# Attention B of a hybrid block: the turned stacks of its projections one to two tiles later, the keys laid out twice, entry and exit in another order

## The chip, the cores and the metric

The kernel runs on one core of a Trainium2 chip. The core has five engines that run beside each other: PE multiplies matrices, DVE and ACT work element by element and can read PE's results, POOL works element by element on the on-chip memory alone, and SP issues transfers. Each takes its own instructions in the order in which they are written; between engines semaphores hold an instruction back until another has finished. The metric is the device time of one execution in microseconds, the median of several runs.

## The reference

Four stages add to a stream `x` of 2 x 512 tokens and 512 columns: attention A (quantised weights), a mixture of eight low-rank experts, attention B, and the experts again. The change touches attention B only:

```
q = (resid @ Wq).reshape(B, T, N_HEADS, D_HEAD)...          # 32 heads of 16 columns
k = (resid @ Wk).reshape(B, T, N_KV_HEADS, D_HEAD)...       # 8 heads, each shared by 4 q heads
v = (resid @ Wv).reshape(B, T, N_KV_HEADS, D_HEAD)...
q = q * cos + _rotate_half(q) * sin
k = k * cos + _rotate_half(k) * sin
att = einsum('bhgqd,bhkd->bhgqk', qg, k) / sqrt(D_HEAD), causal
ctx = einsum('bhgqk,bhkd->bhgqd', softmax(att), v)
out = ctx @ Wo                                              # x = x + out
```

## The kernel before

All work on attention B goes by tiles of 128 tokens, eight of them (`NT`; `ST` = 4 belong to each of the two batches). Values are kept as a high and a low float16 half, so each projection is three matmuls for each of four blocks of 128 input columns.

**Projection, tile t.** PE makes q of the tile (`wide(..., "b_q")`, bank t % 2) and then k and v (`"b_kv"`, bank 5 or 6). DVE multiplies q by cosine and sine (the rotation, lines 1850 and 1851, `rope_products`), POOL adds the two products (line 642), ACT writes the high half twice into `q_stack` (line 924, `stack_high`), and POOL subtracts it for the low half (line 649; for the last tile DVE does this, line 1889). The keys go the same way into `k_stack`: DVE rotates, POOL adds (644), ACT makes the high half (928), DVE the low half (1859, `kv_low`), which stands in DVE's order ahead of the rotation of the next tile's q. A head then has 64 columns, 16 for each product of a high or low half of q with a high or low half of k.

**Turned stacks.** The scores need these columns on the partitions, so PE multiplies each 128 x 128 piece by a unit matrix (line 1267, `stack_t`). A unit is four pieces, one bank of PSUM: four units of q and one of k for a tile, through banks 2 and 7 by turns. ACT copies units 0 and 1 and DVE units 2 and 3 into `qt_b`; the key unit is copied by ACT in four copies of 64 partitions (line 952), since each key head must lie in both halves of the partitions of `kt_b`. Before, the units of tile t - 1 stand behind the q projection, behind the k/v projection and behind the transposes of LayerNorm's output (line 996, `ln_t`) of tile t.

**The quads.** The softmax runs over 16 quads of heads (`SETS`; even ones are batch 0, odd ones batch 1). For each, PE computes six score blocks (`b_scores(quad, half, i)`, lines 1310 and 1295; block i covers i + 1 key tiles) into two pairs of banks, DVE takes the row maxima (`b_max`: line 1918, or 1915 and 1916 for the split block i = 2) and frees the pair, POOL splits the maxima into three bfloat16 terms (665 to 673), PE turns them (1322, `b_turn_max`), DVE copies them (1925, `b_max_out`), and PE computes the scores again with the keys on the partitions, less the maxima (`b_keys`, five steps, lines 1329, 1334, 1295). ACT takes their exponentials (746, 750), PE multiplies with v (1386, `b_pv`), ACT copies the result out (756), PE turns it back (1396, `b_ctx_turn`) and DVE divides by the row sums (1900, 1902, `b_ctx`). The score blocks and turns take two pairs of banks by turns, in the order of the table `B_STEPS`: step n is issued when the maxima of step n - 2 have been read. In the loop of quads the work of three quads is mixed; `b_pv` lags by one quad.

**Exit.** For each tile PE turns B's output (line 1191, `turn`), ACT makes the high half (886, `m_high`), DVE the low one (1789, `m_low`), PE does the output projection (`second(..., "b_o")`) and DVE adds it to `x` (1795).

What sets the order is the order of the calls, written out by hand for each engine.

## Time and profile before

| | us |
|---|---|
| runs (3): median, lowest, highest | 1044.24, 1041.33, 1045.87 |
| the profiled execution: its time, its span | 1044.38, 1042.5 |
| PE busy, DVE busy, ACT busy, POOL busy in the span | 965.8, 804.2, 620.6, 580.4 |
| projections of B (first q matmul to the last tile's rotation) | 752.2 to 802.3 |
| entry: to the first copy of turned maxima | 802.3 to 820.8 |
| quads, one every 8.4 | 820.8 to 957 |
| exit: to the second output projection | 957 to 967.9 |

Times in the trace are counted from the span's start. PE's busy time counts matmuls by their modelled ends, which overlap; the distance from one start to the next is what a matmul costs in a row of them. The clock in a windows row is the mean over the stretch of two levels, 1.0 for 2.4 GHz and 0.5 for 1.2 GHz.

### The profile page before, as it was taken

Reading aid. Unit: us, or ns where it says so; the run is one execution under the profiler, and the core shown is the slowest. Engines: PE = TensorE matmul, PEld = TensorE weight load, DVE = VectorE, ACT = ScalarE, POOL = GpSimd, SP = SyncE. Lnnn points to the kernel's source line nnn. Section 1 sums busy time; section 2 is a strip of 40 time slices with the busy share of each in tenths; the row PEclk is TensorE's granted clock in tenths of the full one; section 3 lists DMA queues with packets and bytes.
Section 4 is the critical chain, followed back from the end, with each engine's and each line's share of the span. In section 5 each row is a group of like instructions: output and inputs, shape, how many; then the busy total and the mean of one; then the engine's idle time right before and its main releaser. Section 6 shows DMA issues by size and latency. Waiting matters only on the chain.

```text
span 1042.5 us, 21597 instructions
## 1 busy us (share of the span) xinstructions
PE 965.8 (93%) x7715; PEld 533.3 (51%) x7715; DVE 804.2 (77%) x1869; ACT 620.6 (60%) x1362; POOL 580.4 (56%) x570
## 2 busy tenths in 40 slices
PE   3698999999999999999999999689987799998998
PEld 1244555555555555555555555345555455554554
DVE  5877887887887887887887888767867888882744
ACT  2267666666666666666666655444377488886131
POOL 3768876876886876876876873143655011110111
PEclk9989999999999999999999999899999699999999
DMA  8164475374475374475374374400000000000002
GB/s 288 48 194 123 87 198 132 76 197 131 77 197 131 76 197 131 77 191 133 81 197 131 77 158 137 91 1 2 1 1 2 1 2 3 3 2 2 1 1 81
DMA packets 179895, 95.48 MB, mean 92 GB/s; under 512 B 168032, under 2 KB 168544, under 8 KB 175200
## 3 DMA queue, kind: packets, MB, share of 16 engines
q1 hardware_dynamic: 170016, 49.64, 22.1%
q10 hardware_dynamic: 9792, 44.59, 13.2%
q8 instruction: 66, 1.08, 0.4%
q14 instruction: 21, 0.17, 0.1%
HBM read 50.17 MB, written 2.10 MB: 50 GB/s over the span
## 4 chain that ended last, share of the span: by engine, by line
PE 74%; DVE 9%; POOL 5%; ACT 5%; issue 5%; DMA 1%; SPq 0%; ACTq 0%; DVEq 0%; POOLq 0%
PE bank L986 14%; PE bank L987 14%; PE bank L988 14%; PE bank L1386 4%; PE bank L1073 3%; PE bank L1075 3%; PE bank L1074 3%; PE bank L1093 3%; PE bank L1095 3%; PE bank L1094 3%; PE bank L1329 2%; PE bank L1310 2%; PE bank L1334 2%; PE bank L1295 1%; DVE bank L1584 1%
## 5 line engine op out<-in xcount | busy, mean ns | idle before, releaser
L501 POOL TENSOR_TENSOR rt<-rt 128x512 f32<-128x512 f32 x80 | 101.1, 1267 | 137.9 <-DVE rt L1569 137.9
L1601 DVE SCALAR_TENSOR_TENSOR bw_hi<-bank,rden,bw_hi 128x128 f16<-128x128 f32 (+3 forms) x256 | 123.3, 544 | 61.4 <-ACT bw_hi L765 61.4
L734 ACT ACTIVATE bank<-bank,shift,c_score 128x128 f32<-128x128 f32 (+3 forms) x256 | 147.3, 605 | 2.1
L1584 DVE CUSTOM_DVE_ANT_0 bank<-bank,mask_w 128x512 f32<-128x512 f32 (+3 forms) x256 | 118.1, 520 | 21.6 <-PE bank L1075 21.3
L765 ACT ACTIVATE bw_hi<-bank,rden 128x128 f16<-128x128 f32 (+3 forms) x256 | 114.5, 536 | 25.3 <-DVE rden L1594 25.2
L729 ACT ACTIVATE shift<-smax,c_score 128x4 f32<-128x4 f32 x64 | 19.0, 297 | 163.4 <-DVE smax L1584 163.4
L986 PE MATMUL bank<-xt,wq_hi 128*128 128x512 f16 x256 | 99.2, 387 | 2.2 <-DVE rt L1569 1.8
L746 ACT ACTIVATE pt<-bank,c_score_b 128x512 f32<-128x512 f32 x128 | 81.1, 686 | 29.7 <-PE bank L1295 29.7
L987 PE MATMUL bank<-xt,wq_hi 128*128 128x512 f16 x256 | 98.7, 385 | 0.0
L988 PE MATMUL bank<-xt,wq_lo 128*128 128x512 f16 x256 | 98.5, 385 | 0.0
L986 PE MATMUL bank<-wo_hi,arena 128*128 128x512 f16 x256 | 97.5, 381 | 0.6 <-DVE x L1613 0.6
L987 PE MATMUL bank<-wo_lo,arena 128*128 128x512 f16 x256 | 97.5, 381 | 0.0
L988 PE MATMUL bank<-wo_hi,arena 128*128 128x512 f16 x256 | 97.3, 380 | 0.0
L508 POOL TENSOR_TENSOR arena<-rt,arena 128x512 f16<-128x512 f32 x80 | 92.3, 1158 | 6.5 <-ACT arena L718 5.7
L1073 PE MATMUL bank<-arena 128*128 128x512 f16 (+3 forms) x256 | 74.4, 303 | 16.3 <-DVE bw_hi L1601 8.8
L1093 PE MATMUL bank<-bw_lo,arena 128*128 128x512 f16 (+3 forms) x256 | 77.2, 302 | 7.5 <-DMA bw_lo<-bw_hi 7.1
L1074 PE MATMUL bank<-arena 128*128 128x512 f16 (+3 forms) x256 | 77.7, 303 | 0.0
L1094 PE MATMUL bank<-bw_lo,arena 128*128 128x512 f16 (+3 forms) x256 | 77.3, 302 | 0.0
L1075 PE MATMUL bank<-arena 128*128 128x512 f16 (+3 forms) x256 | 74.9, 304 | 0.0
L1095 PE MATMUL bank<-bw_lo,arena 128*128 128x512 f16 (+3 forms) x256 | 74.0, 302 | 0.0
L1918 DVE TENSOR_REDUCE smax_b<-bank 128x2 f32<-128x1024 f32 (+1 forms) x64 | 58.8, 954 | 17.6 <-PE bank L1295 17.4
L1567 DVE TENSOR_TENSOR rt<-bank,sin_a 64x512 f32<-64x512 f32 x80 | 55.5, 693 | 20.4 <-PE bank L988 18.6
(234 smaller groups left out, 2619.6 us busy)
## 6 DMA issues: line engine op xcount, KB each, us to landing
qcode<-in_q_codes ACTq DMA_DIRECT2D x8, 1024.0 KB, 5.0
qscale<-in_q_scales ACTq DMA_DIRECT2D x8, 1024.0 KB, 8.0
ocode<-in_o_codes ACTq DMA_DIRECT2D x7, 1024.0 KB, 4.9
oscale<-in_o_scales ACTq DMA_DIRECT2D x7, 1024.0 KB, 8.8
kvcode<-in_k_codes ACTq DMA_DIRECT2D x8, 256.0 KB, 8.7
kvcode<-in_v_codes ACTq DMA_DIRECT2D x8, 256.0 KB, 9.0
kvscale<-in_k_scales ACTq DMA_DIRECT2D x8, 256.0 KB, 8.9
kvscale<-in_v_scales ACTq DMA_DIRECT2D x8, 256.0 KB, 9.2
```

The source lines that it names most:

```text
L734: act.activation(a_rows(i, s), a_rows(i, s), ACT.Exp, bias=shift[:, s % 2, c:c + 1], scale=c_score[:, 0:1], accum_out=bank[3][:, SUMS_AT + ...
L765: act.activation(p_row[:, s % 2, HI_AT[i]:HI_AT[i] + P_STEP * i + 1:P_STEP], turned_back(i, s), ACT.Copy, scale=rden[:, s % 2, c:c + 1]).t ...
L986: pe.matmul(out_ap, a_hi, b_hi, start=(k == 0), stop=False)
L987: pe.matmul(out_ap, a_hi, b_lo, start=False, stop=False)
L988: return pe.matmul(out_ap, a_lo, b_hi, start=False, stop=(stop and k == n - 1))
L1073: pe.matmul(o_ap, q_hi[:, s, qs], k_hi[:, b, 0:w], start=True, stop=False)
L1074: pe.matmul(o_ap, q_hi[:, s, qs], k_lo[:, b, 0:w], start=False, stop=False)
L1075: mm = pe.matmul(o_ap, q_lo[:, s, qs], k_hi[:, b, 0:w], start=False, stop=True)
L1093: pe.matmul(o_ap, v_hi[:, b, vs], hi, start=(kt == 0), stop=False)
L1094: pe.matmul(o_ap, v_hi[:, b, vs], lo, start=False, stop=False)
L1584: dve.tensor_tensor_reduce(bank[bk][:, o:o + (i + 1) * P], bank[bk][:, o:o + (i + 1) * P], mask_w[:, S - (i + 1) * P:S], 1.0, LOWEST, ALU. ...
L1601: dve.scalar_tensor_tensor(out=p_row[:, s % 2, LO_AT[i]:LO_AT[i] + P_STEP * i + 1:P_STEP], in0=turned_back(i, s), scalar=rden[:, s % 2, c: ...
```

## The change

- **Turned stacks.** There are six units for a tile: four of q, two of k. Units 0 and 1 of a tile are turned behind the k/v projection of the next tile, units 2 and 3 behind the first quarter of the q projection two tiles later, the two key units behind its third quarter. LayerNorm's transposes move to between q and k/v projections, and DVE's and ACT's LayerNorm steps with them. For the last two tiles the units go through banks 4 and 7 and ACT copies all six.
- **Keys twice.** `k_stack` has 128 columns for a key head (each half four times), so a turned piece is one key head in both halves of the partitions. ACT's four copies of 64 partitions become two of 128. ACT's high key half and DVE's low one are 512 columns wide and not 256. In `q_stack` the order of the halves is high, high, low, low and in `k_stack` high, low by turns.
- **Last tile.** Its low q half is POOL's too.
- **Entry.** The score blocks of quad 0 are written between the units of tiles 6 and 7; of quad 1 the table has only four blocks ahead of the loop, and the first turned maxima come after the first of these and not after all four.
- **Exit.** Tiles 0 and 1 of B's output are turned ahead of the last quad's `b_pv`, the first output projection stands behind it and ahead of the last `b_ctx_turn`; ACT's and DVE's halves move likewise.

DVE in the projection tiles, two tiles before the stage's last. `rq` and `rk` are the rotated q and k, `xt` LayerNorm's output turned, `xn` before it is turned, `qt_b` the copies of turned units; the line of `kv_low` is that with `k_stack`. Before:

```order
L1482 SCALAR_TENSOR_TENSOR xt<-bank,xt 128x4x128
L1477 TENSOR_SCALAR xn<-x,mv,rstd 128x512
L1859 TENSOR_TENSOR k_stack<-rk,k_stack 128x8x32
L1850 TENSOR_TENSOR rq<-bank,sin_b 128x32x8 x2
L1851 TENSOR_TENSOR rq<-bank,cos_b 128x512
L1850 TENSOR_TENSOR rk<-bank,sin_b 128x8x8 x2
L1851 TENSOR_TENSOR rk<-bank,cos_b 128x128
L1866 CAST qt_b<-bank 128x4x128 x2
```

Now:

```order
L1503 SCALAR_TENSOR_TENSOR xt<-bank,xt 128x4x128
L1871 TENSOR_TENSOR rk<-bank,sin_b 128x8x8 x2
L1872 TENSOR_TENSOR rk<-bank,cos_b 128x128
L1498 TENSOR_SCALAR xn<-x,mv,rstd 128x512
L1887 CAST qt_b<-bank 128x4x128 x2
L1880 TENSOR_TENSOR k_stack<-rk,k_stack 128x32x16
L1871 TENSOR_TENSOR rq<-bank,sin_b 128x32x8 x2
L1872 TENSOR_TENSOR rq<-bank,cos_b 128x512
```

LayerNorm's low half (`xt`) now stands between the rotations of q and k and its normalisation (`xn`) ahead of the copies; the keys' low half still stands right ahead of the q rotation.

PE at the entry. `k_stack` and `q_stack` rows are units (x8 is two, x4 of k before is one), `kt_b,qt_b` rows are score blocks with `sel` the masks. Before, from the last units of tile 6:

```order
L1267 MATMUL bank<-ident_h,q_stack 128x128 x8
L1267 MATMUL bank<-ident_h,k_stack 128x128 x4
L1310 MATMUL bank<-kt_b,qt_b 128x512 x2
L1295 MATMUL bank<-sel 128x64 x4
L1267 MATMUL bank<-ident_h,q_stack 128x128 x16
L1267 MATMUL bank<-ident_h,k_stack 128x128 x4
L1310 MATMUL bank<-kt_b,qt_b 128x384 x2
L1295 MATMUL bank<-sel 128x64 x4
L1310 MATMUL bank<-kt_b,qt_b 128x128 x2
L1295 MATMUL bank<-sel 128x64 x4
L1310 MATMUL bank<-kt_b,qt_b 128x256 x2
```

Now, from the last part of the third block of quad 0:

```order
L1317 MATMUL bank<-kt_b,qt_b 128x256 x2
L1302 MATMUL bank<-sel 128x64 x4
L1272 MATMUL bank<-ident_h,k_stack 128x128 x8
L1317 MATMUL bank<-kt_b,qt_b 128x512 x2
L1302 MATMUL bank<-sel 128x64 x4
L1272 MATMUL bank<-ident_h,q_stack 128x128 x8
L1317 MATMUL bank<-kt_b,qt_b 128x384 x2
L1302 MATMUL bank<-sel 128x64 x4
L1317 MATMUL bank<-kt_b,qt_b 128x128 x2
L1302 MATMUL bank<-sel 128x64 x4
L1272 MATMUL bank<-ident_h,q_stack 128x128 x8
L1272 MATMUL bank<-ident_h,k_stack 128x128 x8
```

All five units of tile 7 stood behind the first block; now they are two, then four, each behind another block, and the keys of tile 6 come in between too.

DVE at the entry. `smax_b` rows are the maxima. Before, from the last tile's key rotation:

```order
L1850 TENSOR_TENSOR rk<-bank,sin_b 128x8x8 x2
L1851 TENSOR_TENSOR rk<-bank,cos_b 128x128
L1866 CAST qt_b<-bank 128x4x128 x2
L1889 TENSOR_TENSOR q_stack<-rq,q_stack 128x64x16
L1859 TENSOR_TENSOR k_stack<-rk,k_stack 128x8x32
L1866 CAST qt_b<-bank 128x4x128 x2
L1918 TENSOR_REDUCE smax_b<-bank 128x2
L1915 TENSOR_REDUCE smax_b<-bank 128x2
L1916 TENSOR_REDUCE smax_b<-bank 128x2
```

Now, from the same place:

```order
L1871 TENSOR_TENSOR rk<-bank,sin_b 128x8x8 x2
L1872 TENSOR_TENSOR rk<-bank,cos_b 128x128
L1931 TENSOR_REDUCE smax_b<-bank 128x2
L1880 TENSOR_TENSOR k_stack<-rk,k_stack 128x32x16
L1928 TENSOR_REDUCE smax_b<-bank 128x2
L1929 TENSOR_REDUCE smax_b<-bank 128x2
L1931 TENSOR_REDUCE smax_b<-bank 128x2 x2
L1928 TENSOR_REDUCE smax_b<-bank 128x2
L1929 TENSOR_REDUCE smax_b<-bank 128x2
```

The low q half (line 1889) and all copies of turned units are gone from between; the keys' low half stands behind the first maximum.

PE at the exit. `pt,bv` is the product with v, `ident,ctx_t` a turn of its result, `ident,ctx_b` a turn of B's output, `bw_hi,mt_hi` the output projection. Before:

```order
L1396 MATMUL bank<-ident,ctx_t 128x128 x4
L1386 MATMUL bank<-pt,bv 32x512 x4
L1386 MATMUL bank<-pt,bv 32x384 x4
L1386 MATMUL bank<-pt,bv 32x256 x4
L1386 MATMUL bank<-pt,bv 32x128 x4
L1396 MATMUL bank<-ident,ctx_t 128x128 x4
L1191 MATMUL bank<-ident,ctx_b 128x128 x8
L986 MATMUL bank<-bw_hi,mt_hi 128x512
L987 MATMUL bank<-bw_lo,mt_hi 128x512
L988 MATMUL bank<-bw_hi,mt_lo 128x512
```

Now:

```order
L1413 MATMUL bank<-ident,ctx_t 128x128 x4
L1197 MATMUL bank<-ident,ctx_b 128x128 x8
L1403 MATMUL bank<-pt,bv 32x512 x4
L1403 MATMUL bank<-pt,bv 32x384 x4
L1403 MATMUL bank<-pt,bv 32x256 x4
L1403 MATMUL bank<-pt,bv 32x128 x4
L992 MATMUL bank<-bw_hi,mt_hi 128x512
L993 MATMUL bank<-bw_lo,mt_hi 128x512
L994 MATMUL bank<-bw_hi,mt_lo 128x512
```

The two turns of B's output went ahead of the last product, and the projection follows it at once.

```diff
 SETS = 2 * KV_HEADS
-B_STEPS = [(0, 0, 3), (0, 0, 2), (0, 0, 1), (0, 1, 3)]
-for _q in range(SETS):
+B_STEPS = [(0, 0, 3), (0, 0, 2), (0, 0, 1), (0, 1, 3), (0, 1, 2), (0, 1, 1), (1, 0, 2), (0, "max", 0), (1, 0, 3),
...
+def t_bank(t, unit):
+
+    return ((2, 7) if t < NT - 2 else (4, 7))[unit % 2]
...
-        k_stack = staged("k_stack", [P, 2, KV_HEADS * B_ST], F16)
+        k_stack = staged("k_stack", [P, 2, KV_HEADS * 2 * B_ST], F16)
...
-                if t < NT - 1:
-                    pool.wait_ge(bq_hi, t + 1)
...
+                pool.wait_ge(bq_hi, t + 1)
+                st = q_stack[:, i2].rearrange("p (h a e d) -> p h a e d", h=B_HEADS, a=2, e=2)
...
             for t in range(NT):
-                if t:
-                    q_out(t - 1)
-                stack_high(t)
+                if t >= 2:
+                    stack_out(t - 2, (4, 5))
                 if t + 2 < NT:
                     ln_hi(2, t + 2)
                 if t:
-                    k_out(t - 1)
-            q_out(NT - 1)
-            k_out(NT - 1)
+                    stack_out(t - 1, (0, 1))
+                stack_high(t)
+            stack_out(NT - 2, range(2, UNITS))
+            stack_out(NT - 1, range(UNITS))
...
-                wide(bank[t % 2][:], t, "b_q", D).then_inc(bq_ps, 1)
-                if t:
-                    stack_t(t - 1, (0, 1))
+                wide(bank[t % 2][:], t, "b_q", D, range(0, 1))
+                if t >= 2:
+                    stack_t(t - 2, (2, 3))
+                wide(bank[t % 2][:], t, "b_q", D, range(1, 3))
+                if t >= 2:
+                    stack_t(t - 2, (4, 5))
+                wide(bank[t % 2][:], t, "b_q", D, range(3, 4)).then_inc(bq_ps, 1)
+                if t + 2 < NT:
+                    ln_t(2, t + 2)
...
+            stack_t(NT - 2, (2, 3))
...
             b_scores(0, 0, 3)
...
             b_scores(0, 0, 2)
             b_scores(0, 0, 1)
+            stack_t(NT - 2, (4, 5))
             b_scores(0, 1, 3)
...
+            stack_t(NT - 1, (0, 1))
+            b_scores(0, 1, 2)
+            stack_t(NT - 1, range(2, UNITS))
+            b_scores(0, 1, 1)
...
+            b_scores(1, 0, 2)
+            b_turn_max(0)
+            b_scores(1, 0, 3)
+            b_keys(0, 0)
+            b_scores(1, 0, 1)
+            b_scores(1, 1, 3)
...
+                if q == SETS:
+                    turn(NT, ctx_b[:, 0], bctx, 2 * KV_HEADS - 1)
+                    turn(NT + 1, ctx_b[:, 1], bctx, 2 * KV_HEADS - 1)
...
+                if q == SETS:
+                    second(NT, "b_o")
...
             for t in range(NT):
+                if t + 3 < NT:
+                    ln_norm(2, t + 3)
+                if t >= 2:
+                    stack_out(t - 2)
                 if t:
                     kv_low(t - 1)
...
-            for i in (3, 2, 1):
-                b_max(0, 0, i)
+            b_max(0, 0, 3)
+            kv_low(NT - 1)
+            b_max(0, 0, 2)
...
+                if q == SETS:
+                    m_low(NT, 1.0)
+                    m_low(NT + 1, 1.0)
```

## Rows read from the trace of the kernel before

**Rows 1.** Windows: stretch, its us, busy PE, PEld, DVE, ACT, POOL, clock, DMA.
```profile
780.00:800.00 20.00, 17.19 (x143) 11.29 (x141) 15.36 (x33) 16.36 (x31) 11.90 (x10) 1.00 0.00 1
808.00:809.00 1.00, 0.79 (x8) 0.55 (x8) 0.44 (x1) 0.56 (x2) 0.00 (x0) 0.83 0.00 0
829.00:830.00 1.00, 0.97 (x22) 0.64 (x18) 1.00 (x2) 0.94 (x2) 0.21 (x1) 0.93 0.00 0
860.00:880.00 20.00, 20.00 (x366) 10.90 (x364) 16.95 (x26) 16.18 (x27) 3.53 (x15) 1.00 0.01 3
958.00:959.00 1.00, 1.00 (x12) 0.40 (x16) 0.00 (x0) 0.00 (x0) 0.00 (x0) 0.93 0.00 0
962.00:963.00 1.00, 0.62 (x6) 0.62 (x7) 0.00 (x0) 0.32 (x1) 0.00 (x0) 0.87 0.00 0
```

**Rows 2.** Order of time, tile 6: start, us, engine, line, operation [idle before <-releaser].
```profile
794.81 1.08 ACT L938 ACTIVATE qt_b<-bank 128x512 f16<-128x512 f32 x2
...
794.97 0.68 DVE L1851 TENSOR_TENSOR rq<-bank,cos_b 128x512 f32<-128x512 f32 x1
...
797.03 1.06 ACT L924 ACTIVATE q_stack<-rq 128x1024 f16<-128x1024 f32 x1 [1.13 <-POOL rq L642]
...
798.16 2.13 POOL L649 TENSOR_TENSOR q_stack<-rq,q_stack 128x1024 f16<-128x1024 f32 x1 [0.48 <-ACT q_stack L924]
...
798.42 2.15 DVE L1859 TENSOR_TENSOR k_stack<-rk,k_stack 128x256 f16<-128x256 f32 x1
...
800.90 0.76 DVE L1850 TENSOR_TENSOR rq<-bank,sin_b 128x256 f32<-128x256 f32 x2 [0.33 <-PE bank L988]
...
801.57 0.68 DVE L1851 TENSOR_TENSOR rq<-bank,cos_b 128x512 f32<-128x512 f32 x1
```

**Rows 3.** Order of time, the entry: DVE's key half and maxima, POOL's split.
```profile
805.86 0.42 DVE L1859 TENSOR_TENSOR k_stack<-rk,k_stack 128x256 f16<-128x256 f32 x1
...
809.84 1.22 DVE L1918 TENSOR_REDUCE smax_b<-bank 128x2 f32<-128x1024 f32 x1
...
810.98 0.95 DVE L1915 TENSOR_REDUCE smax_b<-bank 128x2 f32<-128x768 f32 x1
...
812.17 0.68 DVE L1918 TENSOR_REDUCE smax_b<-bank 128x2 f32<-128x512 f32 x1
...
818.50 0.23 POOL L665 TENSOR_TENSOR m_stack<-smax_b,one 128x16 bf16<-128x16 f32 x1 [14.49 <-DVE smax_b L1918]
...
820.75 0.69 DVE L1925 CAST m_turned<-bank 128x512 bf16<-128x512 f32 x1 [0.30 <-PE bank L1322]
...
821.51 0.96 DVE L1915 TENSOR_REDUCE smax_b<-bank 128x2 f32<-128x768 f32 x1
```

**Rows 4.** Order of time, PE: the turned keys of one tile.
```profile
784.75 0.38 PE L1267 MATMUL bank<-ident_h,k_stack 128*128 128x128 f16 x4 [0.44 <-DVE qt_b L1866]
```

**Rows 5.** Order of time, PE: the exit from the quads into the output projection.
```profile
957.99 3.69 PE L1386 MATMUL bank<-pt,bv 128*32 128x512 f32 x32 [0.81 <-DVE ctx_b L1902]
962.38 0.66 PE L1396 MATMUL bank<-ident,ctx_t 128*128 128x128 f32 x4 [0.70 <-ACT ctx_t L756]
962.87 1.04 PE L1191 MATMUL bank<-ident,ctx_b 128*128 128x128 f32 x8
964.88 0.39 PE L986 MATMUL bank<-bw_hi,mt_hi 128*128 128x512 f16 x1 [0.98 <-DVE mt_lo L1789]
...
967.49 0.60 PE L1191 MATMUL bank<-ident,ctx_b 128*128 128x128 f32 x4
967.92 0.38 PE L986 MATMUL bank<-bw_hi,mt_hi 128*128 128x512 f16 x1
```

**Rows 6.** Order of time, PE: key blocks and turns of the first two quads.
```profile
823.41 0.51 PE L1329 MATMUL bank<-qt_b,kt_b 64*128 64x384 f16 x2
...
830.07 0.40 PE L1322 MATMUL bank<-ident_b,m_stack 128*128 128x128 bf16 x4
...
833.05 0.33 PE L1329 MATMUL bank<-qt_b,kt_b 64*128 64x384 f16 x2
...
838.58 0.40 PE L1322 MATMUL bank<-ident_b,m_stack 128*128 128x128 bf16 x4
```

More of the change, by code:

```diff
@@ L107 @@
 SETS = 2 * KV_HEADS
-B_STEPS = [(0, 0, 3), (0, 0, 2), (0, 0, 1), (0, 1, 3)]
-for _q in range(SETS):
+B_STEPS = [(0, 0, 3), (0, 0, 2), (0, 0, 1), (0, 1, 3), (0, 1, 2), (0, 1, 1), (1, 0, 2), (0, "max", 0), (1, 0, 3),
+           (1, 0, 1), (1, 1, 3)]
+for _q in range(1, SETS):
     B_STEPS += [(_q, 1, 2)]
@@ L164, in ring_holder, with act_units, dve_units @@
     return None
-def t_bank(unit):
-    return (2, 7)[unit % 2]
+UNITS = 6
+ACT_UNITS = (0, 1, 4, 5)
+def t_bank(t, unit):
+    return ((2, 7) if t < NT - 2 else (4, 7))[unit % 2]
+def act_units(t, unit):
+    before = len(ACT_UNITS) * min(t, NT - 2) + UNITS * max(t - (NT - 2), 0)
+    return before + (unit + 1 if t >= NT - 2 else ACT_UNITS.index(unit) + 1)
+def dve_units(t, unit):
+    return 2 * t + unit - 1
 def build(nc, t_in, out):
@@ L931, in stack_high, with stack_out @@
                                ACT.Copy, scale=PROJ_DN_B).then_inc(bv_done, 1)
[L933 to L955 removed]
+            def stack_out(t, units):
+                for w in units:
+                    act.wait_ge(bt_ps, UNITS * t + w + 1)
+                    if (t, w) == (0, 4):
+                        act.wait_ge(zeros_done, 4)
+                    to, c = (qt_b, 4 * w) if w < 4 else (kt_b, 4 * (w - 4))
+                    act.activation(to[:, c:c + 4, t * P:(t + 1) * P],
+                                   bank[t_bank(t, w)][:].rearrange("p (c n) -> p c n", c=4), ACT.Copy).then_inc(bt_act, 1)
             ln_hi(2, 0)
@@ L972, in _ @@
                     b_exps(q, range(LOADS - 1))
+                if q == SETS:
+                    m_high(NT, 1.0)
+                    m_high(NT + 1, 1.0)
                 if 1 <= q <= SETS:
@@ L976, in _ @@
                     b_exps(q, range(LOADS - 1, LOADS))
-            for t in range(NT):
+            for t in range(2, NT):
                 m_high(NT + t, 1.0)
@@ L1204, in second, with wide @@
                 mm.then_inc(y_ps, 1)
-            def wide(out_ap, t, name, n):
+            def wide(out_ap, t, name, n, ks=range(KT)):
                 wh = w_hi[name][:].rearrange("p (k n) -> p k n", k=KT)
@@ L1210, in wide @@
                 ts = slice(t * P, (t + 1) * P)
-                for k in range(KT):
+                for k in ks:
                     mm = three(out_ap, xt_hi[:, k, ts], xt_lo[:, k, ts], wh[:, k], wl[:, k], k, KT)
@@ L1397, in b_ctx_turn @@
                 mm.then_inc(bctx_ps, 1)
-            for q in range(-1, SETS + 2):
-                here = 0 <= q < SETS
+            for q in range(SETS + 2):
+                here = q < SETS
                 ahead = q + 1 < SETS
@@ L1405, in _ @@
                     b_scores(q + 1, 1, 2)
-                if here:
+                if here and q:
                     b_keys(q, 0)
@@ L1435, in _ @@
                     b_pv(q - 1, 3)
-            turn(NT, ctx_b[:, 0], bctx, 2 * KV_HEADS - 1)
-            for t in range(NT):
+                if q == SETS:
+                    second(NT, "b_o")
+            for t in range(1, NT):
                 if t + 1 < NT:
@@ L1800, in y_adds @@
                 for t in range(NT):
-                    if t + 1 < NT:
+                    if t + 1 < NT and (t or m0 != NT):
                         m_low(m0 + t + 1, scale)
@@ L1925, in b_max_out @@
                 dve.tensor_copy(m_turned[:, q % 2], bank[2 * (at % 2)]).then_inc(bs_read, 1)
-            for i in (3, 2, 1):
-                b_max(0, 0, i)
+            b_max(0, 0, 3)
+            kv_low(NT - 1)
+            b_max(0, 0, 2)
+            b_max(0, 0, 1)
             b_max(0, 1, 3)
-            for q in range(-1, SETS + 2):
+            b_max(0, 1, 2)
+            b_max(0, 1, 1)
+            b_max(1, 0, 2)
+            b_max_out(0)
+            b_max(1, 0, 3)
+            b_max(1, 0, 1)
+            b_max(1, 1, 3)
+            for q in range(SETS + 2):
                 ahead = q + 1 < SETS
@@ L1946, in _ @@
                     b_max_out(q + 1)
-            m_low(NT, 1.0)
+                if q == SETS:
+                    m_low(NT, 1.0)
+                    m_low(NT + 1, 1.0)
             y_adds(NT, 1.0, c_out_b, 3)
```

96 lines of the change are left out of this document (29 added, 67 removed).

## The prediction

> **What bounds the kernel now.** I read three views: the instructions in order of time over the eight projection tiles of attention B, over the entry into B's softmax and over its exit; then short stretches with TensorE's granted clock; then who released whom. The profiled execution took 1044.38 us for a span of 1042.5; the runs' median is 1044.24, 0.14 lower. The change touches only 754 to 970 us, and inside that not the main loop of quads, where PE is the bound (busy 20.00 of the 20 us from 860 to 880 [rows 1]) and no order changes. So three places count.
>
> *Projection tiles.* [Rows 2] hold one tile. Let T be the moment DVE ends the q rotation (794.97 + 0.68 = 795.65). Then POOL adds, ACT rounds to the high half (from 797.03), POOL subtracts the low half until 798.16 + 2.13 = 800.29, that is T + 4.64. In that time DVE issues the keys' low half (798.42): it took 2.15, where the free one of the same shape took 0.42 [rows 3], and ended 0.28 after POOL's. So DVE's operation on two SBUF operands stood still while POOL's ran. It is ahead of the next rotation in DVE's queue, so the next T is 801.57 + 0.68 = 802.25, 6.60 later. This ring (DVE, POOL, ACT, POOL, DVE) has no PE in it. PE waits too, 0.44 for DVE's copy of a turned unit in each of these tiles [rows 4], but its work is less than a tile: 17.19 of the 20 us from 780 to 800 [rows 1], 86%, are 5.7 of 6.6.
>
> *Entry.* From 804 on PE waits for ACT's and DVE's copies; its clock falls from 2.4 to 1.2 GHz at about 808.7 and comes back at about 829.1 (means 0.83 in 808 to 809 and 0.93 in 829 to 830 [rows 1]). DVE's maxima begin at 809.84 and are the bound until 820.75, where the first turned maxima are copied [rows 3].
>
> *Exit.* After the last product with the probabilities (957.99) PE waits 0.70 for ACT's copy and 0.98 for DVE's low half before the output projection [rows 5].
>
> **The change part by part.** *Turned stacks later, between quarters.* Per tile PE gets one more unit (four matmuls; the five of a tile lie within the 5.7, so at most 0.3): 6.0, still under 6.6. ACT's four half-height key copies become two full ones (1.08 a pair, [rows 2]). PE's two waits go from the places where they stand, but both are slack of the ring. In the new order DVE still issues the keys' low half of tile t ahead of the rotation of t+1; it needs ACT's high key half, which comes after the high q half that starts POOL's 2.13. So it always meets POOL's operation. I expect T to T: 4.64, then the doubled low half behind it, then the rotation 1.35 (800.90, 0.33 after the low half's 800.57, to 802.25). The doubled low half is not in the trace: below, the 0.28 that 256 columns took once released; above, twice the free one, 0.84 [rows 3]. I take 2 x 0.28 = 0.56, since what is left of a held one should be its columns. Sum 6.55 against 6.60, so 7 tiles x -0.05 = -0.3. The third LayerNorm tile moves ahead of the first rotation and costs 0.1 to 0.5 there (DVE and POOL's last rstd meet). I take 0 for the whole stage; by the two ends of the key half (7 x -0.33, 7 x 0.23, with that 0.5) it is -2.3 to +2.1. ACT's high key half, doubled too, stands behind the high q half and off the ring; it cannot cost more than that half's 1.06 [rows 2]. The moved transposes and LayerNorm halves lie beside the 4.64: DVE is busy 15.36 of 20 us [rows 1] with the time held by POOL counted in, so it has 1.5 free in each tile; were that cover gone, each 0.1 over it would lengthen every tile by as much.
>
> The Trainium skill, page "SBUF — State Buffer", section "SBUF: two separate sides", says that VectorE and GpSimd share one port pair as an exclusive lock which whoever starts first keeps for its whole instruction. By that rule the stage stays at 6.55 a tile; without it PE's 6.0 could rule. The 2.15 us of [rows 2] agrees with the lock.
>
> *Entry.* With F = 802.25, the last rotation's end in both. In the changed order the first score block of quad 0 goes out right after F, DVE ends the key rotation some 0.7 after F, and the maximum of 1.14 is done by F + 1.9. Next in DVE's queue stands the low key half of tile 7, and the last tile's low q half is now POOL's instead of DVE's: POOL holds until F + 4.64, the key half ends at F + 5.2. Behind it wait all other maxima. Then, with 1.14 for a 4-block maximum, 1.19 for the split one, 0.6 for a 2-block one (starts 809.84, 810.98, 812.17; 0.68 less the overlap of 0.08 that the first shows [rows 3]): 6.4 and 7.0; the third block's scores are issued only once the first of these has freed its banks, so PE stands from about F + 4.5 to 6.4 with tile 7's first units queued behind it. The six units of tile 7 pass two banks, each pair waiting for ACT's copy of the pair before (1.08 [rows 2] and about 0.3 of latency, and the units themselves, at 1.2 GHz twice as long): the last ends at F + 9.7 to 10.8. Behind it stands the score block whose maximum completes quad 0: done at F + 10.9 to 11.9. From the split on POOL to the copy of the turned maxima 820.75 - 818.50 = 2.25 [rows 3]: F + 13.2 to 14.2, so 815.5 to 816.5, against 820.75: 4.3 to 5.3 earlier. But three maxima that were done by then are now still to come (1.14 + 0.6 + 1.14, with 0.1 to 0.3 of waits): after the copy (0.69) and these, DVE begins the next quad's split maximum at F + 16.9 to 18.1 = 819.2 to 820.4, against 821.51. From that instruction on both engines' orders are the same. Gain 1.1 to 2.4. What follows is PE at the low clock: from the second key block to the next turn 823.41 to 830.07 = 6.66, and one quad later at 2.4 GHz 833.05 to 838.58 = 5.53 [rows 6]. If the clock returns sooner, up to 1.1 more. Entry: -1.1 to -3.5, I take -2.2, the middle of each.
>
> *Exit.* Tiles 0 and 1 of B's output are turned before the last product instead of behind it: 957.99 plus two turns of 0.43 gives 958.9. ACT's and DVE's halves of them then lie beside the product. It took 3.69 (957.99 to 961.68), most of it at 1.2 GHz (clock 0.93 in 958 to 959, 0.87 in 962 to 963 [rows 1]). The clock fell behind the gaps ahead of 957.99, which stay. Begun 0.9 later, the product ends at 962.8 if the low stretch stays where it is (until about 962.3 by that mean; the last 0.5 is then at 2.4 GHz), and at 961.6 if all of it is high (an estimate: 0.9 as before the fall, and two thirds of the 2.8 behind it, for it is not all clock). The first output projection (967.49 - 964.88 = 2.61) covers ACT's copy; the last context turn (0.5 to its whole 0.66) and one turn 0.43 follow without a wait: 965.1 to 966.5 for the second projection, against 967.92. Gain 1.4 to 2.8; I take 1.7, near the shown clock. DVE's normalisation of the last quad now stands between, and adds at most its 0.7 once; the additions that follow have the rest of a 2.61 projection to catch up.
>
> Sum: 0 - 2.2 - 1.7 = -3.9 on 1044.38, 1040.5; on the runs' median 1040.3. That is 0.37%. About 0.5%, 5.2 us, is what a measurement of this kernel can tell from no change.
>
> **The rivals.** *A: the lock does not bind.* Were the low key half free to run beside POOL, the tile would fall to PE's 6.0: 7 x 0.6 = 4.2 less, and the entry's chain would start 1.5 sooner (key half done at F + 3.7): 1040.3 - 5.7 = 1034.6. For it: PE has waits in every tile that the new order takes away. Against: the 2.15 in [rows 2], whose end lies 0.28 after POOL's. The lock rule of the skill's SBUF page, named above, speaks against it too.
>
> *B: the entry gives nothing.* The maxima left over and the low clock eat all 2.2, only the exit's 1.7 stays: 1042.5. For it: DVE has the same maxima to do and stands from F + 1.9 to 4.6. Against: it begins them 7 us earlier than 809.84.
>
> *C: slower.* The new entry spreads PE's work thinly over 15 us; if the clock that falls there does not return in the first quad, the main loop, where PE has no slack (8.51 from 830.07 to 838.58 [rows 6]), runs at 1.2 GHz. By 6.66 against 5.53 with waits in it, and up to twice for pure PE work, a quad costs 1.4 to 8 more. Place: the quads from 826 on. It decides from about one quad (3.9 lost): with two at about 4.5 each, 1040.3 + 9 = 1049.3. Against: at 829.07 the clock came back in a stretch with gaps like these, and the loop has hardly any.
>
> **How the numbers follow.** Forecast 50% (1038 to 1042, its own range from the bounds of entry and exit with a half us for the tiles); B 18% (1042 to 1044.5); A, or an entry at 2.4 GHz throughout with the larger exit, 24% (1033 to 1038); C 8% (1045 to 1050). Faster by over 0.5% (below 1039.0): all of A's share and about a quarter of the forecast's, 0.37; slower (above 1049.5) half of C and a little for the unknown, 0.06; the rest, 0.57, within. The range 1034 to 1045 leaves out C and the far end of A.
>
> **What would show it.** Right: T to T stays at 6.5 to 6.6 with each doubled key half ending some 0.55 after POOL's low half; at the last tile DVE's key half lasts over 2 us behind the first maximum; the first turned maxima are copied 13 to 14.5 us after the last rotation, and the next quad's split maximum starts 17 to 18.5 after it; no wait of PE ahead of the first output projection. Wrong: a tile under 6.2 or over 6.9, low key halves of 0.7 beside POOL, a clock of 1.2 GHz beyond the first quad's end, or a quad of the loop other than 8.4 us.

## The result and the profile after

| | before | after |
|---|---|---|
| median of 20 runs each, us | 1042.45 | 1040.60 |
| lowest, highest | 1040.33, 1047.18 | 1036.67, 1042.52 |
| the profiled execution: its time, its span | 1044.38, 1042.5 | 1041.44, 1039.6 |

The ratio is 0.9975 with a 95% interval of 0.9963 to 0.9987: 1.4 to 3.9 us less, under the 0.5% named in the prediction. The forecast was 1040.3, reckoned as 3.9 less than a median of 1044.24. A second set of runs (e5 below) gave 1041.04 against 1044.67, ratio 0.9963 (0.9948 to 0.9979).

To see where the time came from I cut each trace at four marks: **T0**, the end of the first q rotation; **F**, that of the last; **M1**, the start of DVE's copy of quad 1's turned maxima; and **Y2**, the start of DVE's second addition of B's output into `x`. **M15** is the copy of the turned maxima of the last quad, ahead of Y2. From M1 to M15 all thirteen traces take 116.96 to 117.03, from Y2 to the end 71.8. What is left:

| us | T0 | T0 to F | F to M1 | M15 to Y2 |
|---|---|---|---|---|
| before | 756.31 | 45.94 | 28.48 | 22.99 |
| after | 758.75 | 45.19 | 25.42 | 21.49 |
| difference | +2.44 | -0.75 | -3.06 | -1.50 |

The three stages of the change give 5.3. T0 takes 2.4 back, and 2.2 of these arise in the first 100 us of the program, which both kernels share: DVE's reciprocal in attention A that starts at 101.11 before starts at 103.29 after. Only 0.15 is the change's, since the third LayerNorm tile now stands ahead of the rotation (from the last addition of the experts to T0: 3.93 before, 4.08 after).

*A tile.* DVE, POOL and ACT in order of time, after, one tile from T = 784.59 to 791.04; it answers to [rows 2]:

```profile
784.66 1.26 POOL L660 TENSOR_TENSOR rq<-rq 128x512 f32<-128x512 f32 x1 [1.89 <-DVE rq L1872]
...
785.96 1.06 ACT L941 ACTIVATE q_stack<-rq 128x1024 f16<-128x1024 f32 x1 [0.82 <-POOL rq L660]
...
787.09 2.14 POOL L666 TENSOR_TENSOR q_stack<-rq,q_stack 128x1024 f16<-128x1024 f32 x1 [0.76 <-ACT q_stack L941]
...
787.57 2.21 DVE L1880 TENSOR_TENSOR k_stack<-rk,k_stack 128x512 f16<-128x512 f32 x1 [0.73 <-ACT k_stack L945]
...
789.70 0.74 DVE L1871 TENSOR_TENSOR rq<-bank,sin_b 128x256 f32<-128x256 f32 x2
...
790.37 0.67 DVE L1872 TENSOR_TENSOR rq<-bank,cos_b 128x512 f32<-128x512 f32 x1
```

POOL's low half ends at 789.23, T + 4.64 as before. The doubled key half lasts 2.21 and ends 0.55 later; the rotation starts 0.08 before its recorded end and takes 1.34. T to T is 6.45 to 6.47 in all seven steps, where it was 6.53 to 6.61.

*Stretches.* The windows after (columns as in [rows 1]):

```profile
780.00:800.00 20.00, 19.38 (x165) 12.42 (x164) 17.52 (x31) 13.10 (x25) 11.50 (x10) 1.00 0.00 1
808.00:814.00 6.00, 4.11 (x41) 2.69 (x39) 5.29 (x7) 2.80 (x7) 0.59 (x1) 0.50 0.01 3
814.00:817.50 3.50, 1.56 (x26) 1.00 (x26) 2.09 (x4) 1.58 (x4) 1.15 (x5) 0.98 0.00 0
818.00:821.00 3.00, 2.92 (x31) 1.32 (x30) 2.60 (x4) 1.11 (x2) 0.00 (x0) 0.50 0.02 5
822.00:829.00 7.00, 4.31 (x95) 2.92 (x96) 5.79 (x9) 3.83 (x7) 1.17 (x5) 1.00 0.00 0
958.00:960.00 2.00, 2.00 (x12) 0.39 (x8) 1.24 (x2) 0.42 (x1) 0.00 (x0) 0.50 0.00 0
```

PE is busy 19.38 of 20 us now, with the extra unit of each tile. At the entry its clock is low from 808 to 814, high to 817.5, low again to 821, and high from there; in [rows 1] it came back only at 829. At the exit it is low in 958 to 960.

*Entry.* DVE after, F = 803.94; it answers to [rows 3]:

```profile
804.59 1.23 DVE L1931 TENSOR_REDUCE smax_b<-bank 128x2 f32<-128x1024 f32 x1 [0.18 <-PE bank L1302]
806.93 2.21 DVE L1880 TENSOR_TENSOR k_stack<-rk,k_stack 128x512 f16<-128x512 f32 x1 [1.12 <-ACT k_stack L945]
809.06 0.95 DVE L1928 TENSOR_REDUCE smax_b<-bank 128x2 f32<-128x768 f32 x1
...
811.15 1.23 DVE L1931 TENSOR_REDUCE smax_b<-bank 128x2 f32<-128x1024 f32 x1 [0.21 <-PE bank L1302]
...
815.26 0.69 DVE L1931 TENSOR_REDUCE smax_b<-bank 128x2 f32<-128x512 f32 x1 [1.10 <-PE bank L1302]
...
818.28 0.69 DVE L1938 CAST m_turned<-bank 128x512 bf16<-128x512 f32 x1 [0.73 <-PE bank L1329]
...
822.12 0.95 DVE L1928 TENSOR_REDUCE smax_b<-bank 128x2 f32<-128x768 f32 x1
```

As forecast, the last low key half stands behind the first maximum, is held by POOL for 2.21 and ends at F + 5.20. All other maxima are behind it. The first turned maxima are copied at F + 14.3 (before: F + 18.5), and quad 1's split maximum starts at F + 18.2 (before: F + 19.3). From that maximum to M1 it is 7.24 us, where it was 9.22.

*Quads and exit.* PE after; the first two rows answer to [rows 6], the rest to [rows 5]:

```profile
823.74 0.33 PE L1336 MATMUL bank<-qt_b,kt_b 64*128 64x384 f16 x2
...
828.86 0.34 PE L1329 MATMUL bank<-ident_b,m_stack 128*128 128x128 bf16 x3
...
956.62 1.16 PE L1197 MATMUL bank<-ident,ctx_b 128*128 128x128 f32 x8 [0.81 <-DVE ctx_b L1915]
957.71 3.93 PE L1403 MATMUL bank<-pt,bv 128*32 128x512 f32 x32
961.58 0.39 PE L992 MATMUL bank<-bw_hi,mt_hi 128*128 128x512 f16 x1
...
964.18 0.60 PE L1413 MATMUL bank<-ident,ctx_t 128*128 128x128 f32 x4
964.61 0.60 PE L1197 MATMUL bank<-ident,ctx_b 128*128 128x128 f32 x4
965.05 0.38 PE L992 MATMUL bank<-bw_hi,mt_hi 128*128 128x512 f16 x1
```

From the second key block to the next turn 5.12, where it was 6.66 at the low clock. At the exit the two turns keep their wait of 0.81, the last product and the first projection run without the old waits, and the second output projection starts 8.43 behind the wait for `ctx_b` (956.62 to 965.05); before it was 9.93.

### The profile page after: what moved, and what is told of

Its sections match the earlier page's. It is cut to its first block, busy times and chain, and to the rows that moved or that the text cites. A ratio compares the mean times of both kernels' runs of the same rounds, so it can differ in the third digit from the quotient of the medians.

```text
span 1039.6 us, 21645 instructions
## 1 busy us (share of the span) xinstructions
PE 966.1 (93%) x7747; PEld 533.6 (51%) x7747; DVE 809.8 (78%) x1864; ACT 614.4 (59%) x1350; POOL 582.5 (56%) x571
## 3 DMA queue, kind: packets, MB, share of 16 engines
q8 instruction: 66, 1.08, 0.4%
## 4 chain that ended last, share of the span: by engine, by line
PE 74%; DVE 9%; issue 6%; POOL 5%; ACT 4%; DMA 1%; SPq 0%; ACTq 0%; DVEq 0%; POOLq 0%
PE bank L992 14%; PE bank L993 14%; PE bank L994 14%; PE bank L1403 4%; PE bank L1079 3%; PE bank L1081 3%; PE bank L1080 3%; PE bank L1099 3%; PE bank L1101 3%; PE bank L1100 3%; PE bank L1336 2%; PE bank L1317 2%; PE bank L1341 2%; PE bank L1302 1%; DVE bank L1605 1%
## 5 line engine op out<-in xcount | busy, mean ns | idle before, releaser
L519 POOL TENSOR_TENSOR rt<-rt 128x512 f32<-128x512 f32 x80 | 100.9, 1265 | 140.4 <-DVE rt L1590 140.4
```

## The experiments

My theory: the tile is a ring of DVE, POOL, ACT and POOL closed by the port lock; the entry is late by DVE's held low half; the exit gained its waits. The rivals: PE, or its order, is the bound of the tile; ACT's copies, or the clock, that of the entry. All results first (medians of the runs; "before" is the median of the kernel before in the same session; T0 to Y2 from the one profiled execution):

| | runs | median | before | ratio (95%) | T0 | T0 to F | F to M1 | M15 to Y2 |
|---|---|---|---|---|---|---|---|---|
| e1 | 6 | 1035.93 | 1043.51 | 0.9923 (0.9899-0.9946) | 757.45 | 40.52 | 27.45 | 19.86 |
| e2 | 9 | 1038.41 | 1043.51 | 0.9950 (0.9931-0.9970) | 759.23 | 45.20 | 25.10 | 19.86 |
| e3 | 6 | 1033.18 | 1043.51 | 0.9896 (0.9875-0.9917) | 758.67 | 40.53 | 24.67 | 21.31 |
| e4 | 12 | 1041.71 | 1043.51 | 0.9987 (0.9972-1.0002) | 756.65 | 45.90 | 27.37 | 19.85 |
| e5 | 8 | 1041.04 | 1044.67 | 0.9963 (0.9948-0.9979) | 755.87 | 45.20 | 25.39 | 19.85 |
| e6 | 5 | 1030.72 | 1044.67 | 0.9872 (0.9851-0.9892) | 757.78 | 40.54 | 21.96 | 19.86 |
| e7 | 12 | 1046.39 | 1044.67 | 1.0016 (1.0005-1.0027) | 758.11 | 48.80 | 27.46 | 21.69 |
| e8 | 5 | 1028.47 | 1044.67 | 0.9858 (0.9836-0.9880) | 754.43 | 40.53 | 21.97 | 19.86 |
| e9 | 5 | 1032.10 | 1044.15 | 0.9873 (0.9852-0.9894) | 758.68 | 40.52 | 23.79 | 19.86 |
| e10 | 1 | 1044.66 | 1044.15 | - | 756.36 | 45.92 | 28.47 | 23.27 |
| e11 | 6 | 1048.60 | 1043.80 | 1.0050 (1.0031-1.0068) | 754.79 | 51.31 | 28.87 | 21.69 |

**e1: the ring opened.** In the changed kernel, DVE:

```diff
-                if t:
-                    kv_low(t - 1)
                 dve.wait_ge(bq_ps, t + 1)
                 ...
                 rope_products(bank[5 + t % 2][:, 0:P], ...).then_inc(bk_mul, 1)
+                if t:
+                    kv_low(t - 1)
```

> The changed kernel with one move on VectorE: the keys' low half of tile t-1 stands behind both rotations of tile t instead of ahead of them (its reader on TensorE comes only in tile t+1). Theory (the ring through the lock sets the tile): the rotation of t no longer waits for a low half held by GpSimd, so rotation end to rotation end falls from 6.46 us to what TensorE needs, 5.75 (sum of its durations) to 5.95 (the shortest step its rows show); over 7 tiles 3.6 to 5.0 us less, the whole about 1036 us. Rival (TensorE, busy 19.4 of 20 us, is already the bound): the tile stays at 6.3 to 6.5 and the whole within 1 us of the changed kernel. Second rival: the low half now meets GpSimd's additions and holds VectorE elsewhere, tile 6.0 to 6.3.

Measured: T to T is 6.41 to 5.58 behind a first step of 4.29, the stage 4.67 shorter. The first step alone, in which PE has no unit to turn yet, gives 2.16 of that. POOL and DVE in order of time, and a window of ten us (columns as above):

```profile
781.50 0.92 DVE L1880 TENSOR_TENSOR k_stack<-rk,k_stack 128x512 f16<-128x512 f32 x1
...
781.83 0.91 POOL L662 TENSOR_TENSOR rk<-rk 128x128 f32<-128x128 f32 x1
...
783.24 2.14 POOL L666 TENSOR_TENSOR q_stack<-rq,q_stack 128x1024 f16<-128x1024 f32 x1 [0.51 <-ACT q_stack L941]
...
785.10 0.76 DVE L1871 TENSOR_TENSOR rq<-bank,sin_b 128x256 f32<-128x256 f32 x2 [1.49 <-PE bank L994]
```

```profile
781.00:791.00 10.00, 9.83 (x88) 6.40 (x86) 7.06 (x17) 7.95 (x15) 7.83 (x6) 1.00 0.01 2
```

The rotation no longer waits for the low half but for PE's projection (1.49), and PE is busy 9.83 of 10 us: the ring was the bound of the changed kernel's tile, and PE's work, 5.9 to 6.2, lies close beneath. The low half meets POOL's key addition now, as the second rival said: 0.92 for the one, 0.91 for the other.

**e2: the held low half at the entry.**

```diff
             b_max(0, 0, 3)
-            kv_low(NT - 1)
             b_max(0, 0, 2)
             b_max(0, 0, 1)
+            kv_low(NT - 1)
```

> The changed kernel with one move on VectorE at the entry: the last tile's low key half stands behind the third maximum instead of behind the first. Theory (VectorE stands still for 2.2 us under GpSimd's last low half, and everything at the entry is queued behind it): the low half shrinks from 2.2 us to 0.6, the second and third maxima come some 2 us earlier, the first turned maxima are copied at F + 12.5 to 13.5 (F the end of the last rotation) instead of F + 14.3, and the next quad's split maximum starts at F + 16.3 to 17.4 instead of 18.2: 0.8 to 1.9 us less. Rival (ScalarE's copies of the twelve last units through two banks set the entry): copied at F + 14.0 to 14.5, no gain over 0.4 us. The projection tiles stay at 6.46.

Measured: the low half starts at F + 3.57 and lasts 1.62; the first turned maxima are copied at F + 12.15 and quad 1's split maximum starts at F + 15.93, 2.2 earlier than in the changed kernel, more than the theory's 1.9. But M1 comes only 0.3 earlier: from that split maximum to M1 it is 9.17 instead of 7.24. The clock, 0.56 in the mean of that stretch, took the rest in this execution. By the ratios it is 0.9950 against e5's 0.9963, with intervals that overlap. The rival of ScalarE's copies falls with the 2.2.

**e3: both moves.**

> Both moves of the two kernels above together. If the two causes are independent (ring in the tiles, held low half at the entry), the gains add: 3.6 to 5.0 plus 0.8 to 1.9, so 4.4 to 6.9 us under the changed kernel, about 1034.5 us. If the entry is bound by ScalarE's copies, only the first part shows, about 1036 us. If TensorE is the bound of the tiles, only the second, about 1039.3.

Measured: T0 to F is e1's 40.5, F to M1 2.78 under e1's, which ran at the low clock here as well, and the median 2.75 under e1's: the moves add. DVE at the entry, F = 799.20, and windows of the clock:

```profile
804.27 0.68 DVE L1880 TENSOR_TENSOR k_stack<-rk,k_stack 128x512 f16<-128x512 f32 x1
804.87 1.22 DVE L1931 TENSOR_REDUCE smax_b<-bank 128x2 f32<-128x1024 f32 x1
...
810.41 0.69 DVE L1938 CAST m_turned<-bank 128x512 bf16<-128x512 f32 x1 [0.54 <-PE bank L1329]
...
814.18 0.95 DVE L1928 TENSOR_REDUCE smax_b<-bank 128x2 f32<-128x768 f32 x1
```

```profile
804.00:811.00 7.00, 4.62 (x72) 2.81 (x68) 5.86 (x9) 3.71 (x7) 1.18 (x5) 1.00 0.00 0
812.00:822.00 10.00, 7.75 (x100) 4.26 (x96) 6.74 (x10) 4.41 (x8) 1.18 (x5) 0.50 0.01 2
```

The low half takes 0.68, the first turned maxima are copied at F + 11.2. Yet M1 is at F + 24.7, only 0.75 before the changed kernel's: from 812 to 822 PE runs at 1.2 GHz, behind a stretch in which it was busy 4.62 of 7 us. The profiled execution is the slowest of the six (1035.83, the median 1033.18).

**e4: the exit alone**, on the kernel before (the edits of the change's last bullet, nothing else).

> The kernel before with the exit's edits alone (two turns ahead of the last product, their halves moved with them, the first output projection directly behind the product). Theory: from the start of the last context turn's product chain to the second output projection 8.4 us instead of 9.93, so 1.5 us less, whatever the entry does; the whole about 1041 us where the kernel before has 1042.5. Rival (the gain is taken back later, by the additions into the residual that now come closer together): the output projections start 1.5 us earlier, but the last one and the third LayerNorm end at the same distance as before, the whole unchanged.

Measured: M15 to Y2 is 19.85 against 22.99. But the clock stayed at 2.4 GHz through this exit, and not through that one. Like with like: old order 22.99 and 23.27 (e10) with the low clock, 21.69 (e7, e11) without; new order 21.49 (after) and 21.31 (e3) with, 19.85 (e4, e5) without. So the exit's order is worth 1.5 to 2.0 at either clock, and the clock 1.3 to 1.6 by itself. All of it arrives at the end, so the rival falls. The median alone (ratio up to 1.0002) would not have shown it.

**e5: the changed kernel once more.**

> The changed kernel once more, unchanged, for a second draw of its trace and times beside the others. If the order of instructions alone sets the tiles, tile steps stay at 6.45 to 6.47 and the next quad's split maximum at F + 18.2 within 0.3. If the granted clock at the entry and exit differs from execution to execution, the distance from F to the second quad's turned maxima (25.4 us in the first trace, with 10 us at 1.2 GHz) moves by up to 2 us, and that of the exit (21.5 us from the last turned maxima to the second addition) falls to 19.9 where the clock stays at 2.4 GHz. If the clock's pattern belongs to the kernel, both repeat within 0.3 us.

Measured: tiles 6.44 to 6.47 and F to M1 25.39: the entry, its clock included, repeats within 0.03. The exit does not. Here are windows of the two turns, the last product (954.76 to 957.12) and the projection behind it. In the first trace of the changed kernel the clock was 0.50 from 958 to 960, inside the product:

```profile
954.00:957.00 3.00, 3.00 (x40) 1.53 (x38) 1.29 (x2) 1.09 (x2) 0.00 (x0) 1.00 0.00 0
957.00:960.00 3.00, 3.00 (x22) 1.58 (x17) 0.00 (x0) 0.60 (x1) 0.00 (x0) 1.00 0.00 0
```

**e6: the entry's clock.** e3, with `fill(5, n)` (n matmuls of `ident_h` with 512 columns of a weight into bank 5, which nobody reads) at five places where PE waits; the two added waits make sure that bank 5 is free.

```diff
+            def fill(bk, n):
+                for _ in range(n):
+                    pe.matmul(bank[bk][:], ident_h[:], w_hi["b_q"][:, 0:D], start=True, stop=True)
             ...
             b_scores(0, 0, 2)
+            pe.wait_ge(bk_mul, NT - 1)
+            pe.wait_ge(bv_done, NT - 1)
+            fill(5, 4)
             b_scores(0, 0, 1)
             ...
             b_scores(1, 0, 2)
+            fill(5, 6)
             b_turn_max(0)
```

> Both moves of e3, and 17 matmuls of 512 columns into an unused bank, laid where TensorE waits at the entry (4, 2, 6, 2 and 3 of them at five places); their results are read by nobody. Theory (TensorE's gaps at the entry make the clock fall, and the low clock, not the maxima, sets the first quad): the clock stays at 2.4 GHz, the stretch from the first split maximum of quad 1 to its turned maxima is 7.2 us as in the changed kernel's trace instead of 9.7 in e3, the whole 2 to 3 us under e3. Rival (the clock falls all the same, or the fillers stand in the way): the stretch stays at 9 to 10.5 us and the whole is equal to e3 or up to 1 us slower.

Measured: 2.46 us under e3 by the medians, with intervals of the ratios that overlap. Windows:

```profile
803.00:810.00 7.00, 6.56 (x80) 3.47 (x80) 5.87 (x9) 3.83 (x8) 1.18 (x5) 1.00 0.00 0
811.00:821.00 10.00, 7.32 (x133) 4.22 (x133) 8.78 (x13) 5.94 (x10) 1.18 (x5) 1.00 0.01 2
```

The clock never falls; the first turned maxima are where e3 had them (F + 11.20), the split maximum of quad 1 is 0.27 earlier, and from there to M1 it is 7.25 instead of 9.69. So the low clock was what lengthened the first quad. In all three traces with these fillers (e6, e8, e9) the clock is 1.00 in every window of 1 us from F to F + 30; in all ten without them it falls to 0.50 somewhere there. So PE's gaps at the entry are what brought the low clock.

**e7: the ring opened in the kernel before.**

```diff
-                if t:
-                    kv_low(t - 1)
                 ...
                 rope_products(bank[5 + t % 2][:, 0:P], ...).then_inc(bk_mul, 1)
+                if t:
+                    kv_low(t - 1)
+                if t + 3 < NT:
+                    ln_norm(2, t + 3)
                 if t:
                     stack_out(t - 1)
```

> The kernel before with two moves on VectorE alone: in tile t the keys' low half of t-1 and the LayerNorm of t+3 stand behind both rotations of t instead of ahead of the first; TensorE's order is the old one. Theory (the old tile too is a ring through the lock, first with the held LayerNorm, in the last tiles with the held low half): tiles fall from 6.57 us to 5.9 to 6.2, the whole 2.5 to 4.5 us under the kernel before. Rival (the old order of TensorE, with its waits for ScalarE's and VectorE's copies, holds the tile by itself, and only the new one makes room): 6.4 to 6.6, no gain.

Measured: slower. Behind two first steps of 5.38 and 7.88 it is 7.34 to 7.38 for a tile with a LayerNorm to come and 6.74 without. PE, then DVE:

```profile
781.73 0.38 PE L1267 MATMUL bank<-ident_h,k_stack 128*128 128x128 f16 x4 [1.72 <-DVE qt_b L1866]
```

```profile
779.15 0.35 DVE L1850 TENSOR_TENSOR rk<-bank,sin_b 128x64 f32<-128x64 f32 x2 [0.40 <-PE bank L988]
...
784.74 0.76 DVE L1850 TENSOR_TENSOR rq<-bank,sin_b 128x256 f32<-128x256 f32 x2 [1.86 <-PE bank L988]
```

No gain, as the rival had it, but the tile is longer than its 6.4 to 6.6. DVE's key rotation waits 0.40 for PE's k/v projection. Behind it now stand the two moved instructions and then the copies, and PE stands 1.72 for these ahead of the key unit, where it stood 0.44 before. PE and DVE close a second ring here, and the moves lie in it; the q rotation waits 1.86 for PE.

**e11: the same without delaying the copies.** As e7, but with the low half and the LayerNorm behind `stack_out(t - 1)`.

> e7 without what may have spoilt it: in the kernel before, the keys' low half of t-1 and the LayerNorm of t+3 stand behind both rotations of t and also behind VectorE's two copies of turned units, for which TensorE waits, so that these come no later than in the kernel before. Theory of a second chain (the old order of TensorE with its waits for copies is as long as the ring, e7 had 5.62 us of work and 1.72 of wait in a 7.34 us tile): the wait for the keys' unit is now that of the kernel before, 0.44, plus the low half's 0.41, and the tile 6.4 to 6.7 us, no gain over 6.57. Rival (only the delayed copies spoilt e7, the old order of TensorE has room): 5.9 to 6.2 us a tile, 2.5 to 4.5 us less than the kernel before.

Measured: 6.92 to 7.07 a tile from the third step on, no gain again, and more than either theory said, since the low half is now what PE's key unit waits for. The first two steps are 5.37 and 11.04, and make 3.35 of the 5.37 that the stage is longer: in the second one the low half is held for 1.96, PE waits 2.83 for it, and behind that wait its clock is 0.50 from 766 to 768. PE, and DVE in the last tile:

```profile
780.81 0.40 PE L1267 MATMUL bank<-ident_h,k_stack 128*128 128x128 f16 x4 [1.28 <-DVE k_stack L1859]
```

```profile
804.75 0.76 DVE L1850 TENSOR_TENSOR rq<-bank,sin_b 128x256 f32<-128x256 f32 x2 [3.08 <-PE bank L988]
```

PE waits 1.28 for the low half, and the last rotation 3.08 for PE. In the old order of PE both places behind the rotation lengthened the tile. Neither run leaves PE's own ring as it was, so how short a tile the old order allows by itself is not shown.

**e8: fillers at the exit too** (4 ahead of the turn of the second-last quad's context, 3 behind it, into bank 1).

> e6 and 7 more such matmuls at the exit: 4 ahead of the turn of the second-last quad's context, 3 ahead of the two turns of B's output. Theory (the gaps there make the clock fall during the last product): the clock stays at 2.4 GHz, and from the last turned maxima to the second addition into the residual it is 19.9 us in every execution instead of sometimes 21.4; 0 to 1.5 us under e6. Rival: the clock falls as often as before, or the fillers delay the turns: equal or up to 0.5 us slower than e6.

Inconclusive on the exit: M15 to Y2 is 19.86 in both e6 and e8, each with a high clock in the one execution that was profiled. The median is 2.25 lower, but with 5 runs each the two intervals overlap. It is the fastest kernel here, 12.6 us under the changed one in the same session (e5) and 16.2 under the one before.

**e9: the low half of tile 6 behind the first maximum.**

```diff
-                if t:
+                if 0 < t < NT - 1:
                     kv_low(t - 1)
             ...
             b_max(0, 0, 3)
+            kv_low(NT - 2)
             b_max(0, 0, 2)
```

> e8 with one more move: the low key half of tile 6, which in e3 to e8 stands ahead of the first maximum and is held there 1.5 us by GpSimd's addition, stands behind the first maximum. Theory (the chain of maxima is still late by what VectorE is held): the first maximum starts at F + 0.7 instead of F + 2.1, the first turned maxima are copied at F + 9.7 to 10.7 instead of 11.2, 0.5 to 1.5 us less than e8. Rival (ScalarE's copies of the last units set the entry by now, in e3 the last one ends at F + 8.8): copied at F + 11.0 to 11.5, equal to e8 within 0.5 us.

A miss. DVE at the entry, F = 799.20:

```profile
801.34 1.23 DVE L1946 TENSOR_REDUCE smax_b<-bank 128x2 f32<-128x1024 f32 x1 [1.63 <-PE bank L1302]
802.48 1.91 DVE L1895 TENSOR_TENSOR k_stack<-rk,k_stack 128x512 f16<-128x512 f32 x1
```

The first maximum starts at F + 2.14 as before the move, now waiting 1.63 for PE's scores; and the moved low half falls under POOL's last one and lasts 1.91. M1 is 1.8 later than in e8, the median 3.6 higher, from another session. PE's key units of tile 6 now wait 1.48 for that low half.

**e10: the kernel before once more.**

> The kernel before once more, for a second draw of its trace. If the clock at the entry follows from the kernel's own gaps, it is low again from some 5 us behind F to 22 to 27 us behind it, and the second quad's turned maxima are copied at F + 27.4 to 28.5; tiles 6.53 to 6.61; the exit 23.0 us from the last turned maxima to the second addition where the clock falls there, 21.7 where it does not. If the first trace was an odd one, these differ by more.

Measured: all stages repeat within 0.3 us, the entry's low clock too. POOL and DVE in a tile that still has LayerNorm work:

```profile
771.91 2.13 POOL L649 TENSOR_TENSOR q_stack<-rq,q_stack 128x1024 f16<-128x1024 f32 x1 [0.47 <-ACT q_stack L924]
...
773.43 0.90 DVE L1477 TENSOR_SCALAR xn<-x,mv,rstd 128x512 f32<-128x512 f32 x1
...
774.25 0.41 DVE L1859 TENSOR_TENSOR k_stack<-rk,k_stack 128x256 f16<-128x256 f32 x1
```

In such a tile it is LayerNorm's normalisation that POOL holds (0.90, where the free one took 0.54 in e11); the low half behind it is free, 0.41.

## Why the prediction came out as it did

**Tiles: 6.55 forecast, 6.46 measured; the stage 0 forecast, -0.75 + 0.15 measured.** In the changed kernel the ring binds as described, with the doubled half at 0.55 for 0.56. What failed is the sentence on PE's two waits, "both are slack of the ring". In the kernel before PE's order closed a second ring, as long as DVE's in the later tiles: the k/v projection, DVE's key rotation, its copies, the key unit, the next q projection, and the k/v projection again. [Rows 2] held the sign and I passed over it: that rotation waited 0.33 for PE, with the low half done; the one before waited 0.25. In the three tiles ahead of these PE's q projection and DVE's low half ended within about 0.1 of each other, as in this one of the kernel before:

```profile
780.74 0.38 PE L988 MATMUL bank<-bw_hi,xt 128*128 128x512 f16 x1
780.82 0.41 DVE L1859 TENSOR_TENSOR k_stack<-rk,k_stack 128x256 f16<-128x256 f32 x1
781.16 0.75 DVE L1850 TENSOR_TENSOR rq<-bank,sin_b 128x256 f32<-128x256 f32 x2
```

e7 and e11 show that the second ring is closed, for what they put into it came out in the tile. The change took out PE's waits but for one of 0.9 in an early tile, and the tile fell to DVE's ring, which stayed; with PE's old order in place a move like the one that wins 4.7 in e1 lost 2.9 in e7. That the fall is 0.1 per tile and not 0.05 is a fault of the sum: I added the low half's recorded end to the rotation, and two instructions of DVE overlap by 0.08. A smaller miss: I took tile 6 for all. In tiles with a LayerNorm to come it is the normalisation that is held (e10); the ring is the same length, by luck. The LayerNorm tile ahead of the first rotation cost 0.15, inside the forecast 0.1 to 0.5.

**Entry: -2.2 forecast, -3.06 measured.** The steps of the order came out in turn: key half done at F + 5.20 (5.2), the maximum that completes quad 0 done at F + 12.0 (10.9 to 11.9), first turned maxima at F + 14.3 (13.2 to 14.2), quad 1's split maximum at F + 18.2 (16.9 to 18.1). The last three are just over the late end, which had tile 7's units at 1.2 GHz in it already; where the excess arose is not worked out. The order gave 1.08, at the bottom of 1.1 to 2.4. The mis-sized term is the clock, "up to 1.1 more": it came back for good at F + 17 instead of F + 27 and gave 1.98, the 9.22 from split maximum to M1 less the 7.24. How far it was mis-sized is open: in e4 and e7, which run the old entry, the clock came back at F + 22 to 23 and the same stretch took 8.06 and 8.07, and against these the term is 0.8 and the entry's gain 2.0. e6 shows that the clock can be the larger term at this entry; e2 and e3, whose maxima are 2 to 3 us earlier still, gave most of it back to a low clock in their one trace.

**Exit: -1.7 forecast, -1.50 measured** at the low clock, 1.84 at the high one (e4, e5 against e7, e11): the term held, at the low end of its 1.4 to 2.8. What it did not see is that the low stretch comes and goes from execution to execution, in either order.

**The rivals.** A fell: the lock binds, 2.20 to 2.21 for the key half in all eight tiles, and 0.68 where POOL stood still (e3). The Trainium skill's rule of the exclusive shared port pair ("SBUF — State Buffer", section "SBUF: two separate sides") agrees with that. What A's number took for a missing lock, a tile at PE's 6.0 and 1034.6 in all, came with e1 by going round the lock (1035.93). B fell with the 3.06 (2.0 against e4's entry), C with a mean of 8.36 a quad from M1 to M15.

**The sum.** The time, 1040.6 for 1040.3, is nearer than its parts were, by luck: the forecast took 3.9 from a median that came out 1.8 lower in twenty runs, and the runs give about half of the 3.9. The parts in the traces sum to -5.2 with the 0.15, not -3.9, and the kernel before, 1044.24 in three runs, has 1042.45 in twenty. The medians, of this set and of e5's, give -1.85 and -3.6. What stands between these and -5.2 is not settled. T0, all but 0.15 of it in code that is the same in both, is 754.8 to 758.1 in the five traces with the old program and 754.4 to 759.2 in the eight with the new; the means, 756.4 and 757.6, lie 1.2 apart, with single ones 3 to 5 apart. Nearly all of that is made in the first 100 us: attention A's reciprocal starts at 98.9 to 103.9, with means of 100.9 and 102.1, and from there to T0 it is 655.1 to 656.3 in all thirteen. And the old entry and exit also showed 27.4 (e4, e7) and 21.7 (e7, e11); with e4's entry the parts sum to -4.1. So the two first traces may stand 1 to 2 us too far apart, or the new program starts later; thirteen traces can't tell.
